# Two transformer layers on eight cores: new queue orders for all engines

## The diff under test

Every list of stages is replaced by another order of the same stages. No instruction is added, removed or altered, and the waits inside each stage are the same. The lists were laid out with a least time between TensorE's instruction blocks. In `local_pe` of a normal round `norms(0)` stands ahead of `project(2)`, `scores(0)` ahead of `values(-2)`, and `scores(1)` ahead of `values(-1)`; half of the `early` pieces stand further forward. In `local_act` the first part of the list was moved to the end of the round before, and `evac(-1)` now stands behind `exps(0)`. The core of the diff (the ScalarE and VectorE lists of the two attention blocks are left out):

```diff
@@ -665,13 +665,13 @@

             rounds([
                 (down, 1, -2), (values, 4, -3), (project, 4, 0), (scores, 4, -1), (half_centre, 1, 0),
-                (project, 4, 1), (project_v, 4, 0), (project, 4, 2), (norms, 4, 0), (norms, 4, 1),
-                (half_variance, 1, 0), (values, 4, -2), (scores, 4, 0), (project_out, 4, -3), (early, 8, 0),
-                (values, 4, -1), (scores, 4, 1), (project_out, 4, -2), (project_out, 4, -1), (norms, 4, 2),
-                (early, 8, 1), (centre, 1, -1), (project, 4, 3), (early, 8, 2), (variance, 1, -1),
-                (early, 8, 3), (early, 8, 4), (project_v, 4, 2), (early, 8, 5), (scores, 4, 2),
-                (values, 4, 0), (gate, 1, -1), (hidden, 1, -1), (norms, 4, 3), (project_out, 4, 0),
-                (early, 8, 6), (early, 8, 7)],
+                (half_variance, 1, 0), (early, 8, 0), (project, 4, 1), (project_v, 4, 0), (norms, 4, 0),
+                (project, 4, 2), (norms, 4, 1), (early, 8, 1), (scores, 4, 0), (values, 4, -2),
+                (project_out, 4, -3), (scores, 4, 1), (early, 8, 2), (values, 4, -1), (early, 8, 3),
+                (project_out, 4, -2), (project_out, 4, -1), (norms, 4, 2), (early, 8, 4), (centre, 1, -1),
+                (project, 4, 3), (variance, 1, -1), (early, 8, 5), (project_v, 4, 2), (early, 8, 6),
+                (scores, 4, 2), (values, 4, 0), (gate, 1, -1), (hidden, 1, -1), (early, 8, 7),
+                (norms, 4, 3), (project_out, 4, 0)],
                 (half_centre, half_variance, early))

         def local_act(e):
@@ -784,14 +784,14 @@
                 e.activation(vb[:, t, 0, :], PS[:, B_EARLY[t % 2], 2 * HALF:3 * HALF], ACT.Copy).then_inc(s_eev, 1)

             rounds([
-                (norms, 4, -1), (exps_high, 4, -2), (evac, 4, -3), (squares, 4, 0), (half_square, 1, 0),
-                (exps_low, 4, -1), (exps_high, 4, -1), (half_deviation, 1, 0), (squares, 4, 1),
-                (evac_v, 4, 0), (norms, 4, 0), (evac, 4, -2), (squares, 4, 2), (norms, 4, 1), (evac, 4, -1),
-                (exps_low, 4, 0), (exps_high, 4, 0), (evac_early, 8, -2), (evac_early, 8, -1),
-                (exps_low, 4, 1), (exps_high, 4, 1), (evac_early, 8, 0), (spread, 1, -1), (norms, 4, 2),
-                (evac_early, 8, 1), (evac_early, 8, 2), (deviation, 1, -1), (evac_early, 8, 3),
-                (squares, 4, 3), (evac_v, 4, 2), (gate_table, 1, -1), (evac, 4, 0), (evac_early, 8, 4),
-                (evac_early, 8, 5), (gates, 1, -1), (exps_low, 4, 2)],
+                (squares, 4, 0), (half_square, 1, 0), (exps_low, 4, -1), (half_deviation, 1, 0),
+                (exps_high, 4, -1), (evac_early, 8, -1), (squares, 4, 1), (norms, 4, 0), (evac_v, 4, 0),
+                (norms, 4, 1), (evac_early, 8, 0), (evac_early, 8, 1), (squares, 4, 2), (evac, 4, -2),
+                (evac_early, 8, 2), (exps_low, 4, 0), (exps_high, 4, 0), (evac, 4, -1), (evac_early, 8, 3),
+                (exps_low, 4, 1), (exps_high, 4, 1), (spread, 1, -1), (norms, 4, 2), (evac_early, 8, 4),
+                (deviation, 1, -1), (squares, 4, 3), (evac_v, 4, 2), (gate_table, 1, -1),
+                (evac_early, 8, 5), (evac, 4, 0), (gates, 1, -1), (exps_low, 4, 2), (evac_early, 8, 6),
+                (norms, 4, 3), (exps_high, 4, 2), (evac, 4, 1)],
                 (evac_early, half_square, half_deviation))

         def local_dve(e):
@@ -937,15 +937,15 @@
                         quant(e, 2 + o // OPS, o % OPS)

             rounds([
-                (join, 2, -1), (join, 2, 0), (sums, 4, -2), (partners, 4, 0), (maxima, 4, -1),
-                (rotary, 4, 0), (partners, 4, 1), (turn, 4, -2), (quantize, 7, 1), (rotary, 4, 1),
-                (sums, 4, -1), (partners, 4, 2), (half_apply, 1, 0), (turn, 4, -1), (quantize, 7, 2),
-                (query_norms, 4, 0), (maxima, 4, 0), (weights_behind, 1, -2), (query_norms, 4, 1),
-                (maxima, 4, 1), (quantize, 7, 3), (middle, 1, -1), (sums, 4, 0), (rotary, 4, 2),
-                (weights_before, 1, -1), (turn, 4, 0), (partners, 4, 3), (query_norms, 4, 2),
-                (quantize, 7, 4), (sums, 4, 1), (normed, 1, -1), (maxima, 4, 2), (quantize, 7, 5),
-                (quantize, 7, 6), (turn, 4, 1), (rotary, 4, 3), (gated, 1, -1), (finish, 1, -1),
-                (weights_between, 1, -1), (quantize, 7, 7), (query_norms, 4, 3)],
+                (finish, 1, -2), (quantize, 7, 1), (join, 2, -1), (weights_between, 1, -2), (join, 2, 0),
+                (query_norms, 4, -1), (sums, 4, -2), (partners, 4, 0), (maxima, 4, -1), (rotary, 4, 0),
+                (turn, 4, -2), (partners, 4, 1), (quantize, 7, 2), (weights_behind, 1, -2),
+                (half_apply, 1, 0), (quantize, 7, 3), (sums, 4, -1), (rotary, 4, 1), (partners, 4, 2),
+                (query_norms, 4, 0), (maxima, 4, 0), (turn, 4, -1), (rotary, 4, 2), (query_norms, 4, 1),
+                (maxima, 4, 1), (sums, 4, 0), (quantize, 7, 4), (middle, 1, -1), (quantize, 7, 5),
+                (partners, 4, 3), (query_norms, 4, 2), (turn, 4, 0), (sums, 4, 1), (normed, 1, -1),
+                (quantize, 7, 6), (maxima, 4, 2), (turn, 4, 1), (rotary, 4, 3), (weights_before, 1, -1),
+                (gated, 1, -1), (quantize, 7, 7)],
                 (quantize, join, half_apply))

         def rotary_table(e, l, i):
@@ -997,7 +997,7 @@

             rounds([
                 (rotated, 4, 0), (add, 4, 0), (rotated, 4, 1), (divide, 4, -1), (add, 4, 1),
-                (rotated, 4, 2), (table, 2, 4), (divide, 4, 0), (add, 4, 2), (table, 2, 5), (divide, 4, 1),
+                (rotated, 4, 2), (table, 2, 4), (add, 4, 2), (divide, 4, 0), (table, 2, 5), (divide, 4, 1),
                 (rotated, 4, 3), (add, 4, 3), (divide, 4, 2)])

         def score_bank(k, n, j):
@@ -1102,25 +1102,25 @@

             if k:
                 in_order(k * NS, [
-                    (project_v, 0), (project, 0), (scores, 0), (project, 1), (project_v, 1), (project_v, 2),
-                    (project, 2), (scores, 1), (project, 3), (project_v, 3), (scores, 2), (project, 4),
-                    (project_v, 4), (scores, 3), (project, 5), (project_v, 5), (turn, 0), (scores, 4),
-                    (values, 0), (project, 6), (project_v, 6), (turn, 1), (scores, 5), (project_out, 0),
-                    (values, 1), (turn, 2), (scores, 6), (values, 2), (project_out, 1), (turn, 3),
-                    (project_v, 7), (project, 7), (scores, 7), (values, 3), (turn, 4), (project_out, 2),
-                    (turn, 5), (values, 4), (project_out, 3), (turn, 6), (values, 5), (project_out, 4),
+                    (project_v, 0), (project, 0), (scores, 0), (project, 1), (project_v, 1), (scores, 1),
+                    (project, 2), (project_v, 2), (project, 3), (project_v, 3), (scores, 2), (project_v, 4),
+                    (project, 4), (scores, 3), (project, 5), (project_v, 5), (turn, 0), (scores, 4),
+                    (values, 0), (project, 6), (turn, 1), (project_v, 6), (scores, 5), (values, 1),
+                    (turn, 2), (scores, 6), (values, 2), (project_v, 7), (project, 7), (turn, 3),
+                    (project_out, 0), (scores, 7), (project_out, 1), (turn, 4), (values, 3), (values, 4),
+                    (turn, 5), (project_out, 2), (project_out, 3), (turn, 6), (values, 5), (project_out, 4),
                     (values, 6), (turn, 7), (project_out, 5), (values, 7), (project_out, 6),
                     (project_out, 7)])
             else:
                 in_order(k * NS, [
                     (project, 0), (project_v, 0), (scores, 0), (project, 1), (project, 2), (scores, 1),
-                    (project, 3), (project_v, 1), (project_v, 2), (scores, 2), (project_v, 3), (project, 4),
-                    (turn, 0), (project_v, 4), (scores, 3), (values, 0), (project, 5), (turn, 1),
-                    (scores, 4), (project, 6), (project_out, 0), (turn, 2), (project_v, 5), (scores, 5),
-                    (values, 1), (project_v, 6), (turn, 3), (project_out, 1), (scores, 6), (values, 2),
-                    (project, 7), (turn, 4), (scores, 7), (values, 3), (turn, 5), (project_out, 2),
-                    (values, 4), (project_out, 3), (values, 5), (turn, 6), (project_v, 7), (project_out, 4),
-                    (values, 6), (turn, 7), (project_out, 5), (values, 7), (project_out, 6),
+                    (project_v, 1), (project, 3), (scores, 2), (project, 4), (project, 5), (scores, 3),
+                    (project, 6), (turn, 0), (project_v, 2), (scores, 4), (values, 0), (turn, 1),
+                    (project_v, 3), (scores, 5), (turn, 2), (values, 1), (project_v, 4), (scores, 6),
+                    (turn, 3), (project, 7), (project_out, 0), (values, 2), (scores, 7), (project_v, 5),
+                    (project_out, 1), (turn, 4), (project_v, 6), (values, 3), (project_out, 2), (turn, 5),
+                    (project_out, 3), (project_v, 7), (values, 4), (turn, 6), (project_out, 4), (values, 5),
```

(52 more changed lines are left out.)

## What the kernel has to compute

```python
h = _layernorm(x) * (1 + ca) + sa
x = x + ga * _L0_attn_ref(h, Wq, Wk, Wv, Wo, bo)      # 16 heads of 64, full attention over 256 rows
h = _layernorm(x) * (1 + cb) + sb
x = x + gb * _L0_ffn_ref(h, ...)                      # the six small layers
# second layer, with its own modulation
h = _layernorm(x) * (1 + ca) + sa
x = x + ga * _L1_attn_ref(h, Wq, Wk, Wv, Wo)          # attention in key tiles of 64, running max and sum
h = _layernorm(x) * (1 + cb) + sb
x = x + gb * _L1_ffn_ref(h, w_gate, w_up, w_down)     # linear layers on 4-bit rounded operands

def _L0_ffn_ref(...):
    for i in range(6):
        x = attn_layer(shift_tokens(x), Wqkv[i], q_scale[i], k_scale[i], Wo[i]) + x
        x = ffn_layer(shift_tokens(x), ln_g[i], ln_b[i], W1[i], b1[i], W2[i], b2[i]) + x

def attn_layer(x, Wqkv, qs, ksc, Wo):
    q, k, v = split(x @ Wqkv)
    q = l2norm(q) * qs
    k = l2norm(k) * ksc
    q, k = rotary(q), rotary(k)
    # windows of 32 rows, each sees itself and the window before it
    attn = softmax(mask(q @ k.T * 8))
    return (attn @ v) @ Wo
```

## The kernel as it stood

| what | value |
|---|---|
| time, median of 3 runs | 419.04 us (416.19 to 436.53) |
| time of the profiled execution | 416.44 us |
| its span, on the slowest core | 414.2 us (other cores from 404.8) |
| TensorE matmul busy | 361.2 us (87%), 7897 instructions |
| VectorE busy | 276.8 us (67%), 825 instructions |
| ScalarE busy | 285.5 us (69%), 906 instructions |
| GpSimd busy | 210.5 us (51%), 245 instructions |
| granted TensorE clock, mean on the slowest core | 0.975 |
| TensorE busy from 165 to 210 us (inside the rounds) | 40.11 of 45.00 us |
| TensorE busy from 20 to 70 us (first attention) | 47.09 of 50.00 us |
| TensorE busy from 340 to 360 us (second attention begins) | 15.03 of 20.00 us |

### Its profile

The page is one execution under the profiler, slowest core; times in us unless marked ns, Lnnn a source line. Parts: engine busy times, 40 slices in busy tenths (PEclk is TensorE's granted clock), DMA queues, the critical chain, the costliest instruction groups (busy, mean ns, idle before and its releaser), DMA issues.

```text
span 414.2 us, 19013 instructions; the slowest of 8 cores (404.8 to 414.2 us)
## 1 busy us (share of the span) xinstructions
PE 361.2 (87%) x7897; PEld 295.7 (71%) x7897; DVE 276.8 (67%) x825; ACT 285.5 (69%) x906; POOL 210.5 (51%) x245
## 2 busy tenths in 40 slices
PE   6799997899969897989889986999898998697885
PEld 5567676778858786777768875888787897465564
DVE  1578716676747776676757665676666764899576
ACT  2188834788858887787788966888888864375451
POOL 1135617775755766484757575476556200267100
PEclk8699999999989999999999998999999999899999
DMA  6994015000061004300150005100000000000000
GB/s 135 318 335 164 2 33 172 7 3 3 3 207 54 3 3 157 106 3 5 37 201 25 6 3 206 54 5 3 5 5 3 4 2 2 1 2 0 2 2 13
DMA packets 10480, 23.74 MB, mean 57 GB/s; under 512 B 1086, under 2 KB 8476, under 8 KB 9628
## 3 DMA queue, kind: packets, MB, share of 16 engines
q1 hardware_dynamic: 10396, 22.54, 17.1%
HBM read 22.40 MB, written 0.13 MB: 54 GB/s over the span
## 4 chain that ended last, share of the span: by engine, by line
PE 59%; ACT 14%; DVE 12%; issue 9%; DMA 2%; POOL 2%; SPq 1%; DVEq 0%; ACTq 0%; POOLq 0%
PE PS L493 10%; PE PS L574 7%; ACT SH L723 6%; PE PS L587 4%; PE PS L548 4%; PE PS L528 3%; PE PS L1060 3%; PE PS L515 3%; PE PS L1088 3%; PE PS L612 3%; PE PS L625 3%; PE PS L531 2%; PE PS L1076 2%; PE PS L634 2%; DMA MAT<-in_mats 2%
## 5 line engine op out<-in xcount | busy, mean ns | idle before, releaser
L723 ACT ACTIVATE SH<-PS,nb,rq 128x64 f32<-128x64 f32 x192 | 75.1, 401 | 10.2 <-DVE nb L841 10.1
L984 POOL TENSOR_TENSOR qk<-t,rt 128x512 f32<-128x512 f32 x48 | 61.4, 1279 | 17.2 <-DVE t L814 15.8
L994 POOL TENSOR_TENSOR SH<-SH,rs 128x256 f32<-128x256 f32 x48 | 29.5, 614 | 76.1 <-DVE rs L850 75.9
L974 POOL TENSOR_TENSOR rt<-rt,LT 128x512 f32<-128x512 f32 x48 | 61.1, 1273 | 5.1 <-DVE rt L804 5.1
L493 PE MATMUL PS<-XS,WL 128*128 128x128 f32 x384 | 54.0, 284 | 2.7 <-DVE XS L917 1.1
L493 PEld LDWEIGHTS PS<-XS,WL 128*128 128x128 f32 x384 | 46.5, 191 | 7.4 <-DVE t L814 2.8
L574 PE MATMUL PS<-lpt,lv 32*64 32x64 f32 (+1 forms) x1728 | 36.6, 222 | 12.7 <-issue 9.4
L574 PEld LDWEIGHTS PS<-lpt,lv 32*64 32x64 f32 x1728 | 31.2, 134 | 19.9 <-issue 16.9
L685 ACT ACTIVATE sq<-PS 128x512 f32<-128x512 f32 x48 | 28.5, 593 | 15.9 <-DVE rt L804 15.9
L814 DVE TENSOR_TENSOR t<-PS,LT 128x512 f32<-128x512 f32 x48 | 32.6, 680 | 8.5 <-ACT sq L685 8.2
L723 ACT ACTIVATION_READ_ACCUMULATOR SH<-PS,nb,rq 128x1 f32 x192 | 38.3, 199 | 0.0
(11 more groups left out here) (200 smaller groups left out, 830.9 us busy)
## 6 DMA issues: line engine op xcount, KB each, us to landing
WL<-in_wl SPq DMA_DIRECT2D x6, 2048.0 KB, 9.5
WB<-in_w SPq DMA_DIRECT2D x8, 512.0 KB, 8.2
W<-in_f SPq DMA_DIRECT2D x6, 341.0 KB
WM<-in_wmod SPq DMA_DIRECT2D x2, 384.0 KB, 7.0
W<-in_f SPq DMA_DIRECT2D x6, 128.0 KB
TAB<-in_tabs SPq DMA_DIRECT2D x1, 512.0 KB, 8.1
WG<-in_wgu SPq DMA_DIRECT2D x2, 128.0 KB, 7.3
W<-in_f SPq DMA_DIRECT2D x6, 42.5 KB
```

The source lines that it names most:

```text
L723: x = e.activation(pe_[:, p, u * DH:(u + 1) * DH], PS[:, B_ITEM[n % 2], u * DH:(u + 1) * DH], ACT.Exp, bias=nb[:, p, u:u + 1], scale=rq[:, ...
L974: e.tensor_tensor(x, x, table, ALU.mult).then_inc(s_t2, 1)
L984: e.tensor_tensor(qk[:, :, 2 * g:2 * g + 2, WIN + j * HALF:WIN + (j + 1) * HALF], *(x[:, p, :].rearrange("p (i c n) -> p i c n", i=2, c=2) ...
L994: e.tensor_tensor(pn[:, p, 0:256].rearrange("p (g k) -> p g k", g=4), pe_[:, p, 0:256].rearrange("p (g k) -> p g k", g=4), rs[:, p, 0:4].u ...
```

## Measured

Run time went down by 1.0%.

| kernel | median | runs | ratio to the kernel before, 95% interval |
|---|---|---|---|
| before | 419.77 us (416.13 to 436.53) | 20 | 1 |
| after | 415.38 us (412.43 to 418.26) | 20 | 0.9898 (0.9869 to 0.9927) |

The change makes the kernel about 1% faster. The interval doesn't contain 1. In some executions the cores of one die ran slower for a reason outside the kernel (the 436.53 us of before is one); such executions stand in the medians and ranges of this document, and its ratios leave them out. The forecast was 416 us with a range of 406 to 423 us.

The account below looks back on a forecast made before the run. The prediction took TensorE itself as the limit in the twelve rounds, with only 5.8 us of its waits for other engines open to a reorder. Its terms summed as 419 - 3.5 - 1.5 + 2 = 416 us, range 406 to 423 us.

Parts of the forecast that it names:

- The issue gaps: In the twelve rounds, 9.4 us of TensorE gaps before the values matmuls, explained by no semaphore, were not expected to move.
- The rounds, by a softmax chain that starts earlier: In normal rounds the softmax chain starts up to 0.6 us earlier, taking half of 5.8 us of waits: 3.5 us less.
- The two attention blocks: In the two attention blocks, small swaps were given 1.5 us less.
- The early pieces of the second attention's projections: Thirteenth round: three more 1.2 us pieces before the last centring cost up to 3.6 us, 1.6 us given back: 2 us more.
- The feared way to slower: Each round's last output projection waits 1 us for ScalarE's evacuation, twelve times, and no 3.6 us returns: about 434 us.

## Afterwards

### Why the prediction was right, and what in it was wrong

The main cause of the measured gain of 4.4 us (419.77 to 415.38 us) is that TensorE waits less for its own instructions. The work between the first and the eleventh of the layer outputs, which come once a round (rounds 2 to 11), became 8.6 us shorter on the mean of the eight cores of the profiled executions (the mean core). Of this, 5.7 us are idle time of TensorE that no other engine ended, called issue gaps (12.7 to 7.0 us), and 1.5 us are less busy time for the same matmuls, since the time at the lower clock fell from 9.4 to 4.7 us. Every such idle piece over 0.15 us stands at a boundary between two 16 KB blocks of TensorE's instructions, and each one over 0.7 us ends 1.2 to 1.9 us after such a block has come in by DMA.

Two thirds of the gaps of the kernel before (12.7 us, 4.2 us without the loads) come from four 2 MB weight loads that run in the rounds. With the four loads left out and everything else kept, the old lists took 402.88 us and the new ones 402.59 us, 0.3 us apart, while with the loads they are 4.4 us apart. So about 4 us of the net gain exist only while the loads run. Near 250 us, at the last of them, all eight cores had a gap of 2.2 to 3.1 us before; after, four cores had 2.8 to 3.0 us, one 1.3 us, and three had none. The slow clock behind a gap adds to it: from 256.5 to 260 us in the kernel before, right behind a gap of 2.6 us, the granted clock was 0.53. Shown is that the gaps are waits for instruction blocks, and that the long ones, over 2 us, need the loads, whole or split. That the new lists shrink them by moving the block boundaries against the starts of the loads, and by letting no two boundaries come closer than 2.8 us, is read from the traces and wasn't isolated in a run.

**The forecast of 416 us came close, but its terms did not hold: the errors cancelled, and that is luck.** It started from 419 us and had four steps, 3 us less in all.

- *The issue gaps: no change.* This is the step that failed. It said that a reorder can only take TensorE's 5.8 us of waits for other engines, and that the gaps without a semaphore stay. On the mean core they fell by 5.7 us in rounds 2 to 11, and by 3.1 us even without the four loads (4.2 to 1.1 us). The prediction took "waited for nothing that the profile shows" for a constant of the engine. The trace of before held the hint: the two largest gaps of its slowest core, 4.0 us near 116 us and 2.6 us near 254 us, stood in slices in which the DMA engines were 60% and 50% busy. The gaps were also more than the 9.4 us that it named: 16.5 us in the same stretch, counted over all lines.
- *The rounds, by a softmax chain that starts earlier: 3.5 us less.* Right in direction, wrong in the path. All waits for other engines fell by 2.1 us in rounds 2 to 11 (6.1 to 4.0 us). The wait in front of the values matmuls, where the named chain ends, didn't fall (2.7 to 3.0 us); what vanished is 2.5 us of waits of the norm matmuls for ScalarE's exponentials. Without the loads the same stretch is 4.5 us shorter, near the 3.5 us, but only 2.2 us of it are such waits. Putting the scores blocks ahead of the values blocks wasn't tried alone.
- *The two attention blocks: 1.5 us less.* Wrong in sign. With the blocks' new lists alone the kernel took 421.5 us against 418.4 us, ratio 1.0047 (1.0007 to 1.0087), and the rounds started 2.2 us later on the mean core. TensorE's wait for VectorE's maxima in the first attention grew from 0.3 to 2.9 us on the slowest core. The term had no row behind it: it was set to a gain because the swaps were small.
- *The early pieces of the second attention's projections, five instead of two of them ahead of the last centring: 2 us more.* Right in size for one stretch. From the eleventh to the twelfth output the mean core took 17.2 us before and 19.0 us after. With the pieces put back (in the kernel without the loads) it took 17.3 us again, and the rest behind it 0.7 us longer. So the cost is 1.8 us and not the 3.6 us of three pieces, and 0.7 us and not 1.6 us come back. How much reaches the end wasn't resolved. All eight pieces stand further forward in TensorE's new list, not only half of them.

On the mean core the gaps and the clock gave 7.2 us that the forecast had put at nothing. Against that, the waits gave 1.4 us less than its 3.5 us, the idle pieces of up to 0.15 us grew by 0.8 us, and the first attention cost 1.9 us where 1.5 us of gain stood. That is why 416 us came out beside a measured 415.38 us. The feared way to slower (419 + 12 + 3.6, which is 434.6 us), an output projection that waits for the evacuation behind an exponential stage, didn't occur: no such wait shows in TensorE's list after the change.

### What to carry to other kernels

When a profile shows issue gaps on a busy TensorE, lay them beside the packets of the instruction queue and the DMA slices before you call them fixed, and count the matmuls between them: gaps that stand a constant number of matmuls apart are at the block boundaries. Here four weight loads cost the kernel 15.5 us (402.88 against 418.4 us) although no wait of TensorE for their data shows. Splitting each load into four, one attention item apart, brought 1.6% with the old lists (409.73 against 417.35 us, ratio 0.9838, 0.9762 to 0.9913). The reorder of all engines brought 1.0% (0.9869 to 0.9927). The split changes nothing on the computing engines but the value of one wait. When lists of several stages are changed together, price each stage from a row of its own; a forecast whose terms cancel is no evidence for its terms.

### What the runs showed of the hardware

- TensorE's instructions come in by DMA in blocks of 16 KB (63 packets for 7897 matmuls and as many weight loads, one block for each 125 matmuls), and TensorE stops at a block boundary when the block is late. All 244 issue gaps over 0.15 us in rounds 2 to 11 of four kernels stand at such boundaries, and 4.2 us of them remain on the mean core even without the four 2 MB loads (1.1 us with the new lists).
- One 2 MB load (mostly 6 to 8 us) held back the instruction packets of its core. Blocks that otherwise mostly follow each other 3.5 to 5 us apart came 7.6 to 8.0 us apart over the load near 250 us on the cores with the long gap after the change. TensorE went on 1.2 to 1.9 us after the late block was through.
- TensorE's idle pieces from this reached 5.6 us on one core (before, near 115 us). Right behind a gap of 2.6 us the granted clock fell to 0.53 over the next 3.5 us, nearly all at the 1.2 GHz level; on a core without the gap it stayed at 1.00 through the same load.
- In the profiled execution after the change, identical programs on eight cores ended at 398.6 to 410.9 us, in two groups of four, and the late group is the one with the full gap near 250 us. In other executions other cores were late.
